# Graph attention over a dense adjacency: six of 32 score tiles per period filled by VectorE in a third pair of banks, GpSimd's arithmetic moved to VectorE, loads of 512 columns

**Trace summary.** The page is one execution under the profiler, slowest core; times in us unless marked ns, Lnnn a source line. Parts: engine busy times, 40 slices in busy tenths (PEclk is TensorE's granted clock), DMA queues, the critical chain, the costliest instruction groups (busy, mean ns, idle before and its releaser), DMA issues.

```text
span 1233.2 us, 49197 instructions
## 1 busy us (share of the span) xinstructions
PE 1004.7 (81%) x22886; PEld 413.0 (33%) x22886; DVE 948.7 (77%) x1301; ACT 1143.2 (93%) x1077; POOL 300.6 (24%) x264
## 2 busy tenths in 40 slices
PE   3348898888989898888989888888989888898981
PEld 2123333333334333333334333333333333333330
DVE  7977778698778988789876998789786998687001
ACT  3579999999999999999999999999999999999990
POOL 3010111062113412143212422134210522133105
PEclk8669999999999999999999999999999999999995
DMA  9988667866787578666876787667776867770000
GB/s 219 223 148 139 114 111 124 138 113 114 156 139 119 94 137 172 118 108 123 148 140 112 121 138 148 114 122 128 120 152 121 137 115 144 126 139 3 20 3 9
DMA packets 77917, 150.01 MB, mean 122 GB/s; under 512 B 10960, under 2 KB 11024, under 8 KB 77584
## 3 DMA queue, kind: packets, MB, share of 16 engines
q0 software_dynamic: 65536, 134.23, 63.3%
q1 hardware_dynamic: 12176, 12.63, 3.4%
HBM read 278.94 MB, written 2.13 MB: 228 GB/s over the span
## 4 chain that ended last, share of the span: by engine, by line
ACT 45%; issue 40%; PE 4%; DMA 4%; DVE 4%; POOL 2%; SPq 0%; POOLq 0%; ACTq 0%; DVEq 0%
ACT probs L414 42%; DMA marks<-in_adj_dram 3%; ACT tile_ps L405 2%; DVE junk L508 2%; PE h_ps L766 2%; PE tile_ps L748 1%; PE den_ps L776 1%; DVE marks L499 1%; DMA ent_sb<-n_L_gnn_entity_embs_dram 1%; POOL marks L245 0%; POOL shift_diag L291 0%; ACT y_b L393 0%; PE h_ps L791 0%; SPq L216 0%; POOL e_rstd L334 0%
## 5 line engine op out<-in xcount | busy, mean ns | idle before, releaser
L508 DVE CUSTOM_DVE_ANT_0 junk<-v_bcast,marks 128x2048 bf16<-128x2048 bf16 (+1 forms) x376 | 616.3, 1695 | 1.0
L405 ACT ACTIVATE tile_ps<-w_bcast,v_col 128x1024 f32<-128x1024 f32 x512 | 572.2, 1118 | 16.5
L414 ACT ACTIVATE probs<-tile_ps,v2k_col 128x1024 f32<-128x1024 f32 x512 | 561.3, 1096 | 8.0 <-PE tile_ps L748 7.9
L766 PE MATMUL h_ps<-probs,ent_sb 128*32 128x512 f32 x4096 | 534.6, 594 | 0.5 <-issue 0.3
L748 PE MATMUL tile_ps<-shift_diag,marks 128*32 128x128 bf16 x16384 | 330.9, 221 | 181.9 <-ACT tile_ps L405 134.2
L748 PEld LDWEIGHTS tile_ps<-shift_diag,marks 128*32 128x32 bf16 x16384 | 240.5, 97 | 552.5 <-ACT tile_ps L405 494.4
L499 DVE TENSOR_SCALAR marks<-marks 128x2048 bf16<-128x2048 bf16 x240 | 220.8, 969 | 115.2 <-DMA marks<-in_adj_dram 115.2
L776 PE MATMUL den_ps<-probs,ones_f 128*32 128x512 f32 x2048 | 266.6, 592 | 0.0
L254 POOL DMA_DIRECT2D marks<-in_adj_dram x120 | 96.8, 811 | 628.8 <-PE tile_ps L748 582.6
L776 PEld LDWEIGHTS den_ps<-probs,ones_f 128*32 128x32 f32 x2048 | 63.1, 110 | 157.8 <-issue 157.4
L766 PEld LDWEIGHTS h_ps<-probs,ent_sb 128*32 128x32 f32 x4096 | 93.3, 110 | 4.4 <-issue 4.2
(11 more groups left out here) (93 smaller groups left out, 346.3 us busy)
## 6 DMA issues: line engine op xcount, KB each, us to landing
marks<-in_adj_dram POOLq DMA_DIRECT2D x128, 1024.0 KB, 13.4
w_bcast<-w_kept_rows SPq DMA_DIRECT2D x8, 512.0 KB, 11.8
ent_sb<-n_L_gnn_entity_embs_dram SPq DMA_DIRECT2D x4, 512.0 KB, 6.8
probs<-in_x_dram SPq DMA_DIRECT2D x1, 2048.0 KB, 11.3
x_now<-in_x_dram SPq DMA_DIRECT2D x8, 256.0 KB, 9.9
out_dram<-y_b SPq DMA_DIRECT2D x8, 256.0 KB, 7.7
marks<-in_L_gnn_a_dram SPq DMA_DIRECT2D x2, 0.2 KB, 2.3
w_kept_rows<-w_rows SPq DMA_DIRECT2D x1, 32.0 KB, 6.4
```

What stands on the lines that cost most here:

```text
L405: nc.scalar.activation(tile_ps[t % 2][:, :], w8_bcast[:, s % 2, :], ACT.Relu, bias=v8_col[:, j:j + 1]).then_inc(written, 1)
L414: nc.scalar.activation(probs[:, t % RING, :], tile_ps[t % 2][:, :], ACT.Exp, bias=v2k_col[:, j:j + 1])\
L508: nc.vector.tensor_tensor_reduce(out=junk[:, n % 2, 0:width], in0=v_bcast[:, first:first + width], in1=marks[slot(g)][:, b, at:at + width] ...
L766: mm = nc.tensor.matmul(h_ps[u % 2][h * F + k * G:h * F + (k + 1) * G, :], ent_sb[:, j, k * G:(k + 1) * G], probs[:, t % RING, h * HB:(h + ...
```

**Timings so far.**

| what | value |
| --- | --- |
| time, median of 3 runs | 1233.19 us |
| the profiled execution, its own time | 1235.03 us |
| its span in the trace | 1233.2 us |
| ScalarE busy | 1143.2 us, 93% |
| TensorE busy (matmuls) | 1004.7 us, 81% |
| VectorE busy | 948.7 us, 77% |
| GpSimd busy | 300.6 us, 24% |
| adjacency queue, share of 16 DMA engines | 63.3%, 65536 packets, 134.23 MB |
| VectorE idle before cleans, waiting for loads | 115.2 us |
| VectorE copy of 128x512 fp32 from a bank | 687 ns |
| granted TensorE clock, mean | 0.969 of full speed |

**Task.**

```python
# x (8192, 64) fp32, adj (8192, 8192) int32 of zeros and ones, entity_embs (8192, 64), W (64, 64), a (128, 1)
Wh = x @ W
We = entity_embs @ W
scores = (Wh @ a[:64, 0])[:, None] + (We @ a[64:, 0])[None, :]
e = where(scores > 0, scores, 0.2 * scores)
e = where(adj > 0, e, -9e15)
h = softmax(e, axis=1) @ entity_embs + x
y = x + elu(h)
out = (y - mean(y)) / sqrt(var(y) + 1e-5)      # by row
```

**Modification.** Tiles 2, 13, 17, 21, 25 and 29 of each period are filled by VectorE, in a pair of banks of their own; the exponent of every tile stays on ScalarE. To free the two banks, the sums `h_ps` and `den_ps` have one bank each instead of two, they are copied by ScalarE instead of VectorE, and they are turned into VectorE's banks while those are unused. TensorE's products run up to four tiles behind, spread by `pieces_by`. The diagonal and all of the epilogue except one power are VectorE's now. A load of the adjacency takes 512 columns of eight row blocks instead of 1024 columns of four, and is issued after every fourth tile turned. The third slot's first four loads are all issued after the prologue's mean; before, two of them were issued earlier.

```diff
+    LC = QC // 4
+    BY_DVE = 2, 13, 17, 21, 25, 29
+    TURN_AT = 5, 6, 7, 8
+    HOLD = 4
+    COPY_AT = 2
+    ND = len(BY_DVE)
+    NA = UT - ND
+    def pieces_by(step):
+        last = UT + HOLD - 2
+        loads = [UT / (UT + 1) if m in TURN_AT else 2.0 for m in range(HOLD, last)]
+        done = sum(loads[0:max(0, step - HOLD)]) / sum(loads)
+        return int(PV * done + 0.5) if step < last else PV
...
-        tile_ps = [pb(f"tile_ps{i}", [P, SB], fp32) for i in range(2)]
-        h_ps = [pb(f"h_ps{i}", [P, HB], fp32) for i in range(2)]
-        den_ps = [pb(f"den_ps{i}", [P, HB], fp32) for i in range(2)]
+        act_ps = [pb(f"act_ps{i}", [P, SB], fp32) for i in range(2)]
+        dve_ps = pb("dve_ps", [P, SB], fp32)
+        h_ps = pb("h_ps", [P, HB], fp32)
+        den_ps = pb("den_ps", [P, HB], fp32)
+        turned_h = dve_ps[:, 0:HB].rearrange("p (b h f) -> p h b f", b=HN, h=2)
+        turned_den = dve_ps[:, HB:HB + NB].rearrange("p (b h) -> p h b", b=HN)
...
-            def load_columns(g, h, half):
+            def load_columns(g, k):
...
-                at = (side * UC + c) * QC + h * HC
-                rows = s * NB + half * HN
-                pool.dma_start(marks[slot(g)][:, half * HN:(half + 1) * HN, h * HC:(h + 1) * HC],
-                               adj_rows[:, rows:rows + HN, at:at + HC])\
-                    .then_inc(adj_loaded[slot(g)][2 * h + half], 16)
+                at = (side * UC + c) * QC + k * LC
+                pool.dma_start(marks[slot(g)][:, :, k * LC:(k + 1) * LC], adj_rows[:, s * NB:(s + 1) * NB, at:at + LC])\
+                    .then_inc(adj_loaded[slot(g)][k], 16)
...
             pool.wait_ge(pro_pe, 3)
             pool.wait_ge(pro_dve, PRO_DVE + 1)
-            for h in range(2):
-                load_columns(2, h, 1)
...
+            for k in range(4):
+                load_columns(2, k)
+            for g in range(SLOTS, NU * UC):
+                for k in range(4):
+                    pool.wait_ge(masked, (g - SLOTS) * CT + (k + 1) * (CT // 4))
+                    load_columns(g, k)
+                    if (g - SLOTS) // UC % H and g - SLOTS >= H * UC and (g - SLOTS) % UC == 0 and k == 3:
+                        root((g - SLOTS) // UC // H - 1)
...
         @block.scalar
+            def copy_sums(u):
+                act.wait_ge(pv_done, (u + 1) * PV)
+                if u:
+                    act.wait_ge(epi_ready, u * HN)
+                nc.scalar.activation(den_sb[:, :], den_ps[:, :], ACT.Copy)
+                nc.scalar.activation(hsum[:, :], h_ps[:, :], ACT.Copy).then_inc(copied, 1)
...
             def period(u):
                 s, side = divmod(u, H)
                 for t in range(UT):
-                    if t + 1 < UT:
-                        relu(u, t + 1)
-                    elif u + 1 < NU:
-                        relu(u + 1, 0)
+                    if by_act(t) and nth_of_act(u, t) + 1 < NU * NA:
+                        relu(nth_of_act(u, t) + 1)
                     exp(u, t)
+                    if u and t == COPY_AT:
+                        copy_sums(u - 1)
...
         @block.vector
+            def write(u, i):
+                s, side = divmod(u, H)
+                if u % H == 0 and i == 0:
+                    dve.wait_ge(w8_ready[s % 2], (s // 2 + 1) * 16)
+                if i:
+                    dve.wait_ge(exp_done, u * UT + BY_DVE[i - 1] + 1)
+                elif u:
+                    dve.wait_ge(exp_done, (u - 1) * UT + BY_DVE[-1] + 1)
+                if i == 1 and side:
+                    dve.wait_ge(first_read, s + 1)
+                elif i == 1 and s:
+                    dve.wait_ge(epi_step, (s - 1) * NEPI + EPI_Y)
+                j = side * UT + BY_DVE[i]
+                nc.vector.tensor_scalar(dve_ps[:, :], w8_bcast[:, s % 2, :], nv8_col[:, j:j + 1],
+                                        vk_col[:, j:j + 1], ALU.max, ALU.add).then_inc(dve_written, 1)
...
             def period(u):
...
+                if more:
+                    clean_pieces(a, 0, 4)
+                    maxes_of_half(a, 0, range(HN))
                 if u:
-                    copy_sums(u - 1)
+                    clear_den(u - 1)
                 if s and side == 1:
-                    mean_of_y(s - 1)
...
+                    elu_and_mean(s - 1)
+                if more:
+                    clean_pieces(a, 4, 7)
+                    maxes_of_half(a, 1, range(HN))
+                    clean_pieces(a, 7, 8)
+                    maxes_of_rows(a, third)
                 if u and side == 1:
                     read_first(s)
                 elif u:
                     join(s - 1)
...
+                write(u, 1)
+                if s and side == 0:
+                    add_first(s - 1)
+                if s and side == 1:
+                    variance(s - 1)
+                if more:
+                    maxes_of_rows(a, fourth)
+                write(u, 2)
+                if more:
+                    clean_pieces(b, 0, 4)
+                    maxes_of_half(b, 0, range(HN))
+                if s and side == 1:
+                    normalise(s - 1)
+                write(u, 3)
+                if more:
+                    clean_pieces(b, 4, 7)
+                    maxes_of_half(b, 1, range(HN))
+                write(u, 4)
+                if more:
+                    clean_pieces(b, 7, 8)
+                    maxes_of_rows(b, third)
+                write(u, 5)
+                if more:
+                    maxes_of_rows(b, fourth)
                     guard(v)
                     if v % H:
                         differences(v // H)
+                    write(v, 0)
...
         @block.tensor
             def turn_marks(u, t):
-                pe.wait_ge(written, u * UT + t + 1)
+                if by_act(t):
+                    pe.wait_ge(act_written, nth_of_act(u, t) + 1)
+                    bank = act_ps[nth_of_act(u, t) % 2]
+                else:
+                    pe.wait_ge(dve_written, u * ND + BY_DVE.index(t) + 1)
+                    bank = dve_ps
...
-            def products(u, t):
-                weighted(u, t)
-                if t % 2:
-                    counted(u, t // 2)
+            def products(u, step):
+                for n in range(pieces_by(step), pieces_by(step + 1)):
+                    if n % 3 < 2:
+                        weighted(u, n // 3 * 2 + n % 3)
+                    else:
+                        counted(u, n // 3)
...
-                    if t:
-                        products(u, t - 1)
-                    elif u:
-                        products(u - 1, UT - 1)
+                    if u:
+                        products(u - 1, UT + t)
+                    products(u, t)
                     if u and t in TURN_AT:
                         turn(u - 1, TURN_AT.index(t))
```

More of the change, by code:

```diff
@@ L56, in gat_resnorm_kernel, with by_act, nth_of_act, act_tile @@
     LOW = -3.0e38
+    BY_DVE = 2, 13, 17, 21, 25, 29
+    TURN_AT = 5, 6, 7, 8
+    HOLD = 4
+    COPY_AT = 2
+    def by_act(t):
+        return t not in BY_DVE
+    ND = len(BY_DVE)
+    NA = UT - ND
+    def nth_of_act(u, t):
+        return u * NA + sum(by_act(k) for k in range(t))
+    def act_tile(n):
+        u, k = divmod(n, NA)
+        return u * UT + [t for t in range(UT) if by_act(t)][k]
+    def pieces_by(step):
[3 more added lines that the diff above has]
+        return int(PV * done + 0.5) if step < last else PV
     x_rows = x.rearrange("(p n) f -> p n f", p=P)
@@ L100, in gat_resnorm_kernel @@
         v8_col = sb("v8_col", [P, NT], fp32)
+        nv8_col = sb("nv8_col", [P, NT], fp32)
+        vk_col = sb("vk_col", [P, NT], fp32)
         v2k_col = sb("v2k_col", [P, NT], fp32)
@@ L163, in gat_resnorm_kernel @@
         shift_ready = sem("shift_ready")
-        written = sem("written")
+        act_written = sem("act_written")
+        dve_written = sem("dve_written")
+        cleared = sem("cleared")
         masked = sem("masked")
@@ L174, in gat_resnorm_kernel @@
         elu_exp = sem("elu_exp")
-        pool_epi_step = sem("pool_epi_step")
+        rstd_ready = sem("rstd_ready")
         out_stored = sem("out_stored")
@@ L199, in loads_of, with cleaned_by @@
             return 16 * (g // SLOTS + 1)
-        def cleaned_by(g, h, pair):
-            n = (g % UC) * NB + h * HN + pair + 1
+        def cleaned_by(g, k, half):
+            n = (g % UC) * NB + 2 * k + half + 1
             return (g // UC) * PIECES + n - len(BY_ACT)
@@ L338, in period @@
[L338 to L358, removed]
@@ L372, in _ @@
+            for s in range((NU * UC - SLOTS) // UC // H - 1, NS):
+                root(s)
         @block.scalar
@@ L391, in exp_of_h, with relu @@
             def exp_of_h(s):
[L392 to L397, removed]
+                act.wait_ge(epi_step, s * NEPI + EPI_LOW)
+                nc.scalar.activation(y_c[:, :, :], y_b[:, :, :], ACT.Exp).then_inc(elu_exp, 1)
+            def copy_sums(u):
```

(158 more changed lines are left out.)

127 lines of the change are left out of this document (35 added, 92 removed).

**Effect.** Run time went up by 4.4%.

The kernel after takes 1287.72 us (median of 4 runs, 1282.5 to 1289.93) against 1233.07 us: a ratio of 1.0438, 95% interval [1.0405, 1.0471]. The forecast was 1168 us, faster.

The account below looks back on a forecast made before the run. ScalarE was taken as the bound at 70.3 us a period; three engines would then meet near 66.5 us, saving 61 us over 16 periods, plus 7 us in the tail, less 3 at the start: 1168 us, range 1143 to 1212.

Parts of the forecast that it names:

- Six fills off ScalarE and two copies on it: ScalarE, per 32-tile period: six fills removed (6.7 us), two 512-column copies added (1.2 us); floor falls to about 64.8 us.
- TensorE's work stays the same: TensorE in the steady stretch: 61 to 62 us busy in a period, unchanged, so nearly a bound too.
- VectorE needs 64 to 67 us a period: VectorE: cleans and scans 50 us at medians, plus six fills (8 us), small chain, diagonal and half an epilogue.
- The tail becomes about 7 us shorter: Kernel's tail: GpSimd's chain becomes shorter VectorE passes, saving some 7 us.
- later loads cost 3 us at the start: Kernel's start: later loads of the third slot give back about 3 us.
- The strongest way to slower: Adjacency loads: half-length rows cost more each, VectorE waits for data and late fills beyond 70.3 us a period; slower 0.08.

Follow-up runs that it names:

- wide turns: Adjacency turned by 8 matmuls of 128 columns a tile, not 32 of 32: kernel after 1233.26 us; kernel before, with 512-column loads too, 1234.32 us.

**Why the prediction was wrong.**

The main cause is the load shape. Rows of 512 columns double the packets of the adjacency (65536 to 126976) and raise its share of the DMA engines' time from 63.3% to 77.6%; the 16 KB blocks of TensorE's instructions, which come through the DMA engines too (0.9% of their time), arrive late, and TensorE stands still. A stop is a gap of over 0.8 us between two matmuls inside which such a block lands: 59 of them, 125 us together, after; 7, 10 us together, before. In 49 of the 59 TensorE waited for no semaphore, and all 49 stand at one place of the program, 449 or 450 instructions past 256 times the block's number; the 7 before were waits for fills of ScalarE. It was shown from both sides. With rows of 1024 columns put back and all else kept, the kernel after took 1227.7 us in place of 1287.7, with 5 stops; the short rows alone in the kernel before took it from 1232.5 to 1293.3 us, with 44. And it is the instructions: short rows in the kernel before with less than half as many instructions for TensorE took 1234.3 us beside 1234.2, without a stop, with the adjacency queue at 82.4%.

The Trainium skill, in "Runtime: NRT & Kernel Launch", section "Instruction fetch mechanics", says that an engine's instructions come in blocks of 16 KiB, 256 instructions, the next fetched while the current one runs, and that crossing into the next block is mostly hidden. The traces agree on the block (2.93 MB in 179 packets) and show the crossing hidden before (no stop but waits for fills) and not hidden after (49 stops without a semaphore).

Step by step, in the forecast's own terms:

- Six fills off ScalarE and two copies on it, a floor of about 64.8 us a period. Right as work: ScalarE's busy time fell from 1143.2 to 1046.7 us, and with the adjacency's loads cut to an eighth of their row blocks the period was 65.7 us, the time 1151.7 us.
- TensorE's work stays the same, 61 to 62 us a period, nearly a bound. This step failed: it put the delivery of TensorE's instructions at nothing. Busy time counts what TensorE does once it has its instructions. In a period of 74.9 us after, it stood in stops for 8.4 us on average (125 us in the 14.9 periods counted, 18 us of them in stops that a semaphore ended). It also ran 102 us at 1.2 GHz, and the kernel before at no time between its start, which ends at 85 us, and 1195 us. The trace shows the clock fall at 484.9 us, for instance, after a stop from 481.3 to 483.7 us. Not all of the 102 us is owed to late blocks: with the loads cut to an eighth it was still 38 us.
- VectorE needs 64 to 67 us a period, and that fits. The work came out a little lower, at 62.4 us a period (the twelve periods in the middle): a fill took 1.35 us where 1.33 was estimated, and with GpSimd quiet the longest pass that cleans a piece fell from 2.8 to 1.1 us. What was left out of the sum is VectorE's waiting for data, 115.2 us before, 7.2 us a period, harmless as long as VectorE was off the path. With the long rows put back it was 126.5 us, a quarter of the chain of work that ended last went through the loads, and the period was 71.0 us: the other parts of the change together are worth 5 us (ratio 0.9956), not 65. With the loads cut to an eighth the wait fell to 9.4 us. That this wait is what holds the period with long rows is read from the chain; no run shows it alone.
- The tail becomes about 7 us shorter, and later loads cost 3 us at the start. The tail was right: from the last exponent to the end it went from 32.1 to 25.6 us. The 3 us didn't show: the first exponent started at 75.9 us in place of 77.9.
- The strongest way to slower, transfers of half the row length that make VectorE wait for data, 1245 us. It named the right trigger but the wrong victim. VectorE's wait for data fell (115.2 to 81.7 us); TensorE's for its program grew. The 1245 us was 43 us too low.

What stays open: why a block starts late when the adjacency moves in more packets, whether the number of packets or their share of the time decides it, and how the 60 us divide between standing still and the lower clock; no run separated these.

**What to carry to other kernels.**

A DMA queue's share is a price that others pay too: an engine with many small instructions needs its program delivered through the same DMA engines. Before loads are cut finer, look at that engine's idle time put down to "issue" and at the instruction queue's packets, and if it is short of slack, lower its instruction count or keep rows long. Before work is moved to an engine that waits for data, add that wait to its sum: it was off the path only because the engine was.

**What the runs showed of the hardware.**

- Halving the row of a load that converts to bf16 (2048 bytes written to 1024) took a packet's median time from 173 to 98 ns, 13% more for the same bytes, and its mean time from 191 to 124 ns, 30% more. The whole queue went from 780 to 999 us per engine, 28% more.
- A block of 256 instructions is itself quick (median 0.96 us in every run with 179 blocks but the one with its loads cut to an eighth, 0.98 us there), and in the 59 stops of the kernel after TensorE went on a median of 1.40 us after its end (the count looks at 1 to 2 us). What varies is when the block starts.
- A block starts little ahead of its use. In the kernel after TensorE stood 147 to 449 instructions past 256 times the block's number when its packet started (median 343; before 294, with long rows put back 254), and stopped at 449 or 450. From the earliest start that leaves some 300 instructions: an estimate of 7 us at the 40.7 instructions per us of the kernel before, and of 16 us at the 18.8 of wide turns, where no packet started later than 305.
- 40.7 TensorE instructions per microsecond (2861 weight loads and matmuls in a period of 70.3 us) were still delivered nearly without stops at a queue share of 63.3%, and not at 75%, with the same instructions. At 83 blocks a share of 82.4% was harmless.
- A matmul of 128 columns turned the adjacency in 0.55 us a tile (8 of them) where 32 of 32 columns, side by side, took 0.45: the smaller form is faster on the array and costs four times the instructions.
